# Routing logits made with tokens on the partitions, and an earlier fetch of key blocks

**Trace summary.** The page is one execution under the profiler, slowest core; times in us unless marked ns, Lnnn a source line. Parts: engine busy times, 40 slices in busy tenths (PEclk is TensorE's granted clock), DMA queues, the critical chain, the costliest instruction groups (busy, mean ns, idle before and its releaser), DMA issues.

```text
span 1369.0 us, 31161 instructions
## 1 busy us (share of the span) xinstructions
PE 1338.1 (98%) x8789; PEld 1202.8 (88%) x8789; DVE 937.6 (68%) x2778; ACT 957.4 (70%) x2778; POOL 598.7 (44%) x673
## 2 busy tenths in 40 slices
PE   4999999999999998999999999999999999999999
PEld 4967788888888888999999999999999998888876
DVE  6344767777777707888888888888888875333344
ACT  4213379999999837899988989889888984323321
POOL 2100013333333477777777777777777720000000
PEclk9999999999999999999999999999999999999999
DMA  6809975554664397888888888888888883445201
GB/s 193 304 20 234 273 229 169 181 186 156 201 197 139 109 304 260 300 286 278 288 301 296 281 287 286 299 302 282 281 285 298 296 272 108 122 142 155 83 1 62
DMA packets 233401, 299.35 MB, mean 219 GB/s; under 512 B 29210, under 2 KB 168026, under 8 KB 233346
## 3 DMA queue, kind: packets, MB, share of 16 engines
q1 hardware_dynamic: 202130, 193.93, 44.1%
q0 software_dynamic: 31216, 104.73, 22.7%
HBM read 236.59 MB, written 62.01 MB: 218 GB/s over the span
## 4 chain that ended last, share of the span: by engine, by line
PE 61%; issue 26%; POOL 7%; DVE 3%; DMA 1%; ACT 1%; POOLq 0%; SPq 0%; ACTq 0%; DVEq 0%
PE PS L669 52%; PE PS L666 9%; POOL x1T L599 4%; POOL A_ L621 2%; DVE R_ L1564 1%; DMA M_<-in_L_cond_v_cache,idc 1%; DVE A_ L1564 1%; DVE A_ L1561 1%; ACT R_ L1183 0%; DMA A_<-in_L_cond_log_dt 0%; POOL M_ L643 0%; POOL A_ L632 0%; DVE M_ L1567 0%; DVE A_ L1567 0%; POOLq L596 0%
## 5 line engine op out<-in xcount | busy, mean ns | idle before, releaser
L669 PE MATMUL PS<-R_ 128*128 128x512 f32 (+2 forms) x3112 | 767.9, 390 | 2.2 <-DVE R_ L1564 1.8
L669 PEld LDWEIGHTS PS<-R_ 128*128 128x128 f32 (+1 forms) x3112 | 555.4, 188 | 93.9 <-issue 5.3
L1183 ACT ACTIVATE M_<-PS 128x512 f32<-128x512 f32 (+1 forms) x487 | 269.3, 554 | 136.6 <-PE PS L666 64.7
L1564 DVE TENSOR_TENSOR R_<-A_,R_ 128x416 fp32r<-128x416 f32 (+1 forms) x344 | 229.5, 668 | 162.8 <-ACT R_ L1183 160.7
L1183 ACT ACTIVATE R_<-A_ 128x416 fp32r<-128x416 f32 (+1 forms) x344 | 202.4, 598 | 153.1 <-PE PS L669 145.2
L666 PE MATMUL PS<-cst,M_ 128*128 128x128 f32 x1632 | 251.1, 275 | 8.0 <-DMA M_<-in_L_ffn_gate_w 2.4
L621 POOL DMA_INDIRECT A_<-scratch_kT,idc x212 | 222.4, 1049 | 59.8 <-issue 55.5
L599 POOL TENSOR_TENSOR x1T<-x1T 128x512 f32<-128x512 f32 x80 | 103.1, 1289 | 291.7 <-DVE x1T L1564 291.6
L666 PEld LDWEIGHTS PS<-cst,M_ 128*128 128x128 f32 x1632 | 192.5, 142 | 17.5 <-issue 5.7
L669 PE MATMUL PS<-M_ 128*128 128x128 f32 (+1 forms) x1344 | 197.1, 291 | 2.3 <-DMA M_<-in_L_cond_v_cache,idc 1.6
L669 PE MATMUL PS<-M_,A_ 128*128 128x128 f32 (+3 forms) x1536 | 198.9, 275 | 0.0
(11 more groups left out here) (109 smaller groups left out, 1065.7 us busy)
## 6 DMA issues: line engine op xcount, KB each, us to landing
A_<-scratch_kT SPq DMA_DIRECT2D x300, 128.0 KB
scratch_qT<-M_ SPq DMA_DIRECT2D x32, 512.0 KB, 2.9
M_<-scratch_qT SPq DMA_DIRECT2D x32, 512.0 KB
scratch_oT<-M_ SPq DMA_DIRECT2D x30, 512.0 KB
A_<-scratch_oT SPq DMA_DIRECT2D x8, 1920.0 KB, 10.6
M_<-in_L_cond_k_cache SPq DMA_DIRECT2D x8, 1024.0 KB, 9.6
scratch_kT<-A_ SPq DMA_DIRECT2D x8, 1024.0 KB, 10.2
M_<-in_L_cond_Wq SPq DMA_DIRECT2D x8, 1024.0 KB, 7.5
```

The lines of the kernel that those rows point to most:

```text
L669: return nc.tensor.matmul(o, l, r, start=start, stop=stop)
L1183: return nc.scalar.activation(o, i, ACT.Copy)
L1564: return ve.tensor_tensor(o, a, b, op)
```

**Old kernel.**

- time, median of 3 runs: 1371.08 us (1367.84 to 1373.97)
- profiled execution, its own time: 1370.89 us
- its span: 1369.0 us
- TensorE busy: 1338.1 us, 98%
- TensorE weight loads busy: 1202.8 us, 88%
- VectorE busy: 937.6 us, 68%
- ScalarE busy: 957.4 us, 70%
- GpSimd busy: 598.7 us, 44%
- chain that ended last: TensorE: 61%
- chain that ended last: issue: 26%

**Reference program.**

```python
# block 0: x is (32, 32, 512), 1024 tokens; cond is a masked long convolution
def cond(u, length, ...):                  # by FFT in the reference
    u_m = u * mask[:, None, :]
    y = irfft(rfft(u_m) * rfft(kernel)) + u_m * D[:, None]
    return y * mask[:, None, :]
def ffn(x, base_w, base_b, A, B, router_w):          # R = 64, E = 16
    base_out = einsum('bsi,oi->bso', x, base_w) + base_b
    res_hidden = einsum('bsi,ri->bsr', x, A)
    logits = einsum('bsi,ei->bse', x, router_w)      # 1024 tokens x 16 experts
    probs = softmax(logits); topw, topi = top_k(probs, 2)
    topw = topw / (sum(topw) + 1e-6)
    combine = sum(one_hot(topi) * topw[..., None], axis=-2)
    return base_out + einsum('bse,bsr,eor->bso', combine, res_hidden, B) * 0.5
x = x + ffn(cond(x, ...), ...)
# block 1: attention over a paged cache, then another expert layer
kc = k_cache[block_table]                  # 64 pages of 32 keys, 8 heads of 128
...
scores = einsum('bqhd,bkhd->bhqk', q, k_all) * SCALE
```

**Change tried.** The logits are made after the whole convolution, in 32 products whose stationary side is 128 tokens and whose moving side is the 16 router columns, straight into the layout that route reads (bank 0). The copies and the turning back are gone. ScalarE loads the table of the exponential ahead with a dummy activation and does the exponential before the copies of the hidden products. On TensorE the transposes of the experts' weights stand before one more base product. The key blocks: the second goes to the two slots that held the expert matrices (M_FB), and is issued right behind the first; the third and fourth have their own waits. The copy of the weights that goes to DRAM lies in A_ instead of M_.

```diff
--- before.py
+++ after.py
@@ -92,7 +92,7 @@
 M_W = (16 * KB, 32 * KB)
 M_FB, M_LG = 2, 104 * KB
 M_XH, M_TB, M_ST, M_XL = 64 * KB, 48 * KB, 88 * KB, (80 * KB, 96 * KB)
-M_BL, M_CT, M_ZR = 32 * KB, 16 * KB, 104 * KB
+M_BL, M_ZR = 32 * KB, 104 * KB
 X_RA, X_RB, X_JK = 4 * KB, 8 * KB, 12 * KB
 NCH = (HQ + 2 * HK) * D // 512
 NROT = (HQ + HK) * D // 512 * NT
@@ -166,7 +166,7 @@
         wj_act, wj_dve = sem("wj_act"), sem("wj_dve")
         xh_ok, xl_ok = sem("xh_ok"), sem("xl_ok")
         chain = sem("chain")
-        len_ok, mask_ok, lgt_done, lgt_cp = (sem(n) for n in ("len_ok", "mask_ok", "lgt_done", "lgt_cp"))
+        len_ok, mask_ok = sem("len_ok"), sem("mask_ok")
         par_t, par_c, exp_arg, exp_ok = (sem(n) for n in ("par_t", "par_c", "exp_arg", "exp_ok"))
         sin_arg, sin_ok = sem("sin_arg"), sem("sin_ok")
         taps_in, taps_ps, taps_cp, taps_sb, pad_out, taps_out = (sem(n) for n in (
@@ -352,8 +352,11 @@
 
 
             def key_load(i, half):
-                slot(half, i * 2 + 4 + half,
-                     dap(k_cache, i * (512 * HK * D) + half * 512, [[HK * D, P], [P * HK * D, 4], [1, 512]]))
+                sp.wait_ge(tp_done, (12, 16, 20, 36)[i] + 4 * half * (i > 1))
+                if i:
+                    sp.wait_ge(slot_in[half], (192, 144)[half] + 16 * i)
+                sp.dma_start(slot_all(half + M_FB * (i == 1)),
+                             dap(k_cache, i * (512 * HK * D) + half * 512, [[HK * D, P], [P * HK * D, 4], [1, 512]])).then_inc(slot_in[half], 16)
 
             def key_store(i, half):
                 sp.wait_ge(tp_act, i * 4 + (10 + 2 * half))
@@ -361,10 +364,12 @@
                 sp.dma_start(dap(kT, i * (16 * P * 256) + half * 128, [[256, P], [P * 256, 16], [1, 128]]),
                              v(A_, A_KS[half], [128, 16], [1, 128])).then_inc(kst_out[half], 16)
 
-            key_load(0, 0)
-            key_load(0, 1)
+            for half in range(2):
+                key_load(0, half)
+            for half in range(2):
+                key_load(1, half)
             sp.wait_ge(ct_cp, 1)
-            sp.dma_start(cwT, v(M_, M_CT, [1, TOK], rows=E0)).then_inc(cw_out, 16)
+            sp.dma_start(cwT, v(A_, A_Z1, [1, TOK], rows=E0)).then_inc(cw_out, 16)
             sp.wait_ge(cw_out, 16)
             def repeat_weights(k, t, o, first, n, half):
                 for e in range(2):
@@ -375,11 +380,11 @@
             repeat_weights(1, M_, M_U, 2, 2, 0)
             repeat_weights(2, M_, M_U, 4, 4, 0)
             for half in range(2):
-                key_load(1, half)
                 key_store(0, half)
+                key_load(2, half)
             for half in range(2):
                 repeat_weights(3 + half, A_, A_Z1, half * 4, 4, 1)
-                key_load(2, half)
+            for half in range(2):
                 key_store(1, half)
             for half in range(2):
                 key_load(3, half)
@@ -739,13 +744,14 @@
                 slot_jobs(M_FB + n % 2, n, landed)
 
 
-            def logits_part(g):
-
-                pe.wait_ge(conv_cp, g + 1)
-                for j in range(NJ):
-                    last = mm(bank(g // 4, P, (g % 4) * P, rows=E0), v(small, j * 152 + P, [1, E0]),
-                              v(M_, M_Y + j * TOK + g * 4, [S, B], [1, 4]), j == 0, j == NJ - 1)
-                last.then_inc(lgt_done, 1)
+            def token_logits():
+
+                pe.wait_ge(conv_cp, 8)
+                for t in range(NT):
+                    for j in range(NJ):
+                        last = mm(bank(0, E0, t * E0), v(M_, M_Y + j * TOK + t * P, [1, P]),
+                                  v(small, j * 152 + P, [1, E0]), j == 0, j == NJ - 1)
+                last.then_inc(lg_done, 1)
 
             pe.wait_ge(taps_cp, 2)
             for h in range(S):
@@ -764,9 +770,7 @@
                     if g == 0:
                         pe.wait_ge(tp_act, 8)
                         pe.wait_ge(tp_dve, 8)
-                    else:
-                        logits_part(g - 1)
-            logits_part(7)
+            token_logits()
 
 
             for half in range(2):
@@ -774,11 +778,6 @@
                     last = mm(bank(5 + half), v(small, j * 152, [1, P]),
                               v(M_, M_Y + j * TOK + half * 512, [1, 512]), j == 0, j == NJ - 1)
                 last.then_inc(rh_done, 1)
-                if half == 0:
-                    pe.wait_ge(lgt_cp, 2)
-                    for t in range(NT):
-                        last = tp(bank(4, E0, t * E0), v(M_, M_LG + t * P, [1, P], rows=E0), E0)
-                    last.then_inc(lg_done, 1)
 
             def weights_to_experts(n, e):
 
@@ -824,14 +823,14 @@
                 for j in (0, 1) if q % 2 == 0 else (2, 3):
                     pe.wait_ge((tp_act, tp_dve)[j % 2], n * 2 + j // 2)
                     for k in range(4):
-                        last = tp(bank(j % 2, P, k * P), raw(n % 2, k, j))
+                        last = tp(bank(j % 2, P, k * P), raw(n % 2 + (M_FB if 6 <= n < 8 else 0), k, j))
                     last.then_inc(tp_done, 1)
 
             base_product(0, 3)
             pe.wait_ge(lx_ok, 1)
-            base_product(0, 0)
             keys_part(0)
             weights_to_experts(0, E0)
+            base_product(0, 0)
             pe.wait_ge(rh_cp, 2)
             base_product(0, 1)
             base_product(0, 2)
@@ -1227,6 +1226,8 @@
                     act.wait_ge(tp_done, (2 + i) * 4 + j + 1)
                     copy(rounded(M_BT + (4 * i + j) * 512), bank(j)).then_inc(bth_ok, 1)
 
+            nc.scalar.activation(stat[:, 49:50], cst[:, C_S:C_S + 1], ACT.Exp)
+
             def stage_keys(q):
                 m, j = q // 2, 2 * (q % 2)
                 if m >= 2 and j == 0:
@@ -1249,21 +1250,16 @@
                 copy(hidden_ring(m, 0), wide(A_, A_ZT + (m % 4) * 512)).then_inc(eh_ok, 1)
 
 
-            for half in range(2):
-                act.wait_ge(lgt_done, half * 4 + 4)
-                copy(v(M_, M_LG + half * 16, [4, 4], [S, B], [1, 4], rows=E0),
-                     v(PS, half * 512, [P, 4], [4, B], [1, 4], rows=E0)).then_inc(lgt_cp, 1)
-
             def exp_logits(n, e):
                 act.wait_ge(lx_ok, n + 1)
                 nc.scalar.activation(v(A_, A_SM + P, [1, NT * e]), v(A_, A_SM, [1, NT * e]), ACT.Exp).then_inc(le_ok, 1)
 
+            exp_logits(0, E0)
             for half in range(2):
                 act.wait_ge(rh_done, half + 1)
                 copy(wide(A_, A_RH + half * 512), bank(5 + half)).then_inc(rh_cp, 1)
-            exp_logits(0, E0)
             act.wait_ge(ct_done, 1)
-            copy(v(M_, M_CT, [1, TOK], rows=E0), v(PS, 2 * 512, [1, TOK], rows=E0)).then_inc(ct_cp, 1)
+            copy(v(A_, A_Z1, [1, TOK], rows=E0), v(PS, 2 * 512, [1, TOK], rows=E0)).then_inc(ct_cp, 1)
             act.wait_ge(rope_arg, 1)
             nc.scalar.activation(wide(A_, A_RP + 1024), wide(A_, A_RP), ACT.Sin).then_inc(rope_sin, 1)
             nc.scalar.activation(wide(A_, A_RP + 1536), wide(A_, A_RP), ACT.Sin, scale=0.5).then_inc(rope_sin, 1)
@@ -1714,7 +1710,7 @@
                 cb = lambda i: v(A_, A_SM + P * i, [1, NT], [0, e])
                 num = v(cst, C_M, [0, NT], [1, e])
                 dve.wait_ge(lg_done, n + 1)
-                lg = v(PS, (1 if n else 4) * 512, [e, NT], [1, e])
+                lg = v(PS, n * 512, [e, NT], [1, e])
                 link(ve.tensor_reduce(c1(2), lg, AX_X, ALU.max))
                 tt(a3(0), lg, cb(2), ALU.subtract).then_inc(lx_ok, 1)
                 dve.wait_ge(le_ok, n + 1)
```

**After the run.** The edit hardly moved the run time (+0.45%).

The changed kernel took 1376.8 us, the median of eight runs (1374.6 to 1381.0), the kernel before 1370.6 us in the same rounds (median of eight). The ratio is 1.0045, with a 95% interval of 1.0028 to 1.0062: about 6 us slower, where 1.5 us faster was forecast.

A forecast was written before the change was run, and what follows sets the result against it. TensorE was taken to bound this stretch, with routing work and DMAs hidden. Its work netted to nothing (8.4 - 7.2 - 1.2); waits of 0.4 + 1.1 us vanish, some 1.5 off 1371.1: 1369.5 us, range 1365.8 to 1372.5.

The forecast's parts named there:

- the term for the added products: On TensorE behind the convolution: 32 float32 logits products, two weight loads each, 0.113 us apart, add 7.2 us.
- The way to end slower: In the new logits: small-column products do not overlap their loads, 0.19 us each, 12.2 us; kernel about 1375 us.
- Removed work: On TensorE: eight small logits parts, 7.8 us, and the eight transposes behind them go; together 8.4 us saved.
- The exposed wait for the last masked block of the convolution: Ahead of the new logits: TensorE waits about 1.2 us, as the logits part that covered this is gone.
- The wait for routing weights: On TensorE: weights ready several us earlier, so its 0.43 us wait for them goes.
- The key fetch: Second key block fetched early, third moved up: should take away TensorE's one wait for keys, 1.12 us.
- the fetch of projection weights: The later fetch keeps its place behind the last key block; nothing counted.
- the prediction's near-zero net: On TensorE, removed work less added products and the exposed wait: 8.4 - 7.2 - 1.2, nothing.

**Why the prediction was wrong.**

The forecast was 1.5 us faster, 1369.5 us and at most 1372.5; it came out at 1376.8 us, about 6 us slower than before.

**Main cause.** The 32 new logits products in a row, in which 128 x 128 tokens are the stationary side and the router columns move, bring TensorE's clock down from 2.4 to 1.2 GHz in the midst of a stretch in which it is busy without a break. The profile of the changed kernel has it down for 13.7 us, over most of the logits and half of the hidden products behind them, and this loses 6.8 us. With the same products woven between the hidden ones, and the clock at full in that execution, the way from the convolution to the experts took 70.6 us instead of 77.6. With the key fetch as before, the new logits cost all of the loss (ratio 1.0076); with the logits as before, the new key fetch costs nothing (0.9997). With the 1.1 us of idle time ahead of the new products filled, the clock fell all the same (ratio 1.0038), and with the old products put behind that idle time it stayed up (0.9997). Over the runs the time follows the mean clock: with the woven products five runs at 0.997 to 0.999 took 1369.1 us in the median and five at 0.986 to 0.992 took 1382.1 us, 13 us for a median clock lower by 0.009. The changed kernel had a median clock of 0.993 over its eight runs, the kernel before 0.998 over the 40 runs beside the experiments. A mean clock lower by 0.005 over 1370 us is an estimated loss of 6.9 us, and 6.2 us were measured.

**The step that failed** is the term for the added products, 64 x 0.113 = 7.2 us. The pace was read from rows at full clock, from the end of the convolution, and taken over to a stretch that had not run yet, as if the clock did not depend on what is run. The pace at full clock was right within a tenth or so: at full clock eight parts took 0.81 us, 0.10 us apart, which would make 6.5 us for 64. In the changed kernel the term measured 11.3 us. And the sum had no term at all for the work behind, which slows down too: the untouched hidden products took 9.5 us instead of 7.1. Together these are 6.5 us more than counted, against a miss of 7.7 us in the median.

**The way to end slower** that the prediction named, small products whose loads do not overlap, at 0.19 us each and 12.2 us in all, gave a number near the measured 11.3 by luck: as a mechanism it is wrong, as the 0.81 us for eight show. It also missed the hidden products' 2.4 us, so its total of 1375 us was too low.

**Removed work.** The forecast took 7.8 us off for eight small logits parts. That was right within half a microsecond: six of them stood within the convolution, and it took 28.9 us of work instead of 35.2. But the sum had no term for what the old parts had covered there: the convolution now runs ahead of its data and waits 0.84 us for its taps in the changed kernel. The size varies between executions, from nothing (with 64 moving columns) to 0.84 us.

**The exposed wait for the last masked block of the convolution.** Forecast 1.2 us, measured 1.12.

**The wait for routing weights**, 0.43 us, is gone, as forecast. That the routing is ready earlier (49.1 us after the start of the convolution instead of 53.4) is worth no more, as TensorE has other work.

**The key fetch.** The forecast counted 1.1 us for a wait for keys that was to vanish. It is gone in all five profiled kernels with the new fetch order, and there in all three with the old one (1.12, 1.47 and 1.00 us). But in the changed kernel 1.48 us stand in the same place, for a copy that waits for the store of an earlier key block: the next resource in line, which had no term in the sum. For the fetch of projection weights nothing was counted. Its wait of 1.65 us stood in the profile of the kernel before and in no other, also not in the two others with the old order, so its going is not the change's. The stretch from the first expert product to the first transposes of the tile x1T took 62.5 us in the changed kernel and 64.0 before. That 1.5 us lies near the 1.1 us that were counted is luck: with the old order and the new logits it took 62.5 us too.

**What would have been without the fall.** With the small products woven between the hidden ones, the five runs with a mean clock of 0.997 to 0.999, picked by that clock, took 1369.1 us in the median beside 1369.3 us of the kernel before. So even then the trade of eight broad products for 32 small ones bought next to nothing, as the prediction's near-zero net said.

**What stays open.** Which property of the new products matters was not isolated. A row of full-size weight loads alone does not do it: the convolution has them too, 128 x 128 and 38 in 4.00 us with both units busy all the time, with 32 to 128 moving columns, and it keeps the full clock. Four times the columns behind the same loads (64 instead of 16) did not help. The old form, 16 stationary columns and 128 moving ones, is harmless in the same place. Why the woven form kept the clock in half of its runs only was not found; the five others lack 0.009 of mean clock, nearly twice what the changed kernel lacks, and no trace shows where. Whether the gap lengthens the fall was not settled either: with it filled the fall lasted 6.8 us in the one profiled execution instead of 13.7, but the times of the runs (ratio 1.0038 with 1.0023 to 1.0053, against 1.0045 with 1.0028 to 1.0062) do not tell the two apart.

**What to carry to other kernels.**

When a change puts many small products, each with a weight load of its own, in a row, price them twice, at the full clock and at half, and add the work behind them that would run slow too. A busy share near 100% says nothing of the clock: here it was 100% at 1.2 GHz. For a matrix with few columns against many tokens, the few columns as the stationary side was the form that kept the clock up in this kernel.

**What was not expected of the hardware.**

The granted clock fell while TensorE was busy without a gap and its weight loads too (11.26 of 11.26 us both). It fell in all eight runs of the changed kernel as far as their mean clocks tell (0.989 to 0.995, against 0.995 to 1.000 in 40 runs of the kernel before). With the products woven in, the mean clock was low in only half of the runs, so the same program took 1367 us in one run and 1382 in another. The Trainium skill (TensorE: Matmul & The Clock Gate, section "HAM oscillation — how this bites in real kernels") tells of the clock falling when the engine idles in waits for transfers. Such a wait does not account for this fall: a gap of 1.1 us with the old form behind it left the clock up, and the new form without a gap brought it down.

The weight loads of 128 x 128 float32 tiles in front of 16 columns stand 0.10 us apart at full clock (0.81 us for eight) and about 0.18 us at half clock (11 in 2.00 us), while each is recorded as 0.19 us long at full clock: the length of one load tells little of the pace of many. The same page of the Trainium skill (section "LDWEIGHTS (loading the stationary operand)") has a load's time go by its columns, divided by 1.2 per ns, 107 ns for 128. By that formula the estimate is 64 x 0.107 = 6.8 us. The trace of the kernel with the products woven in agrees (0.10 us apart, which makes 6.5), the changed kernel at its lower clock does not (11.3 us), and there the measurement decides.
